# A recommender tower on eight cores: second top layer with batch rows on partitions, third layer as a product and a sum

**Profiler page.** One profiled execution on the slowest core, in us unless ns is written; L12 is line 12 of the kernel. 1 busy time (PEld: TensorE's weight loads), 2 busy tenths in 40 slices (PEclk: granted clock), 3 DMA queues, 4 the chain that ended last, 5 costly groups with the idle time before them and its releaser, 6 DMA issues.

```text
span 210.4 us, 2213 instructions; the slowest of 8 cores (203.5 to 210.4 us)
## 1 busy us (share of the span) xinstructions
PE 183.1 (87%) x746; PEld 131.8 (63%) x746; DVE 157.4 (75%) x147; ACT 86.9 (41%) x99; POOL 113.6 (54%) x67
## 2 busy tenths in 40 slices
PE   0963967594879589999999999999999999999966
PEld 0753766483654487555867546586677678688744
DVE  0202529454968999899999999989998999999320
ACT  2500371805020842073146045765553784664021
POOL 4773459776532551053400017779995998995000
PEclk9995799889999969999999999999999999999997
DMA  4433595131075319220006910000000000000000
GB/s 67 121 34 116 139 270 139 11 62 16 5 153 111 71 10 236 26 63 3 0 0 148 255 71 3 3 0 0 0 0 3 0 0 0 0 3 0 0 0 0
DMA packets 9606, 11.26 MB, mean 53 GB/s; under 512 B 6834, under 2 KB 7691, under 8 KB 9084
## 3 DMA queue, kind: packets, MB, share of 16 engines
q1 hardware_dynamic: 7610, 8.05, 16.6%
q10 hardware_dynamic: 706, 2.75, 4.5%
q0 software_dynamic: 1280, 0.33, 2.5%
HBM read 9.79 MB, written 0.29 MB: 48 GB/s over the span
## 4 chain that ended last, share of the span: by engine, by line
PE 71%; DMA 9%; issue 6%; ACT 4%; another core or an unknown queue 4%; DVE 4%; SPq 1%; DVEq 0%
PE z L604 28%; PE z L624 9%; PE z L615 9%; PE z L616 9%; DMA x_spread<-w2s 6%; PE right L569 5%; DMA prod<-w0b 3%; PE z L645 3%; PE z L635 2%; PE z L636 2%; DVE prod L745 2%; PE half_prod L674 2%; ACT hi L873 1%; ACT w_hi L929 1%
## 5 line engine op out<-in xcount | busy, mean ns | idle before, releaser
L513 POOL TENSOR_TENSOR lo<-prod,hi 128x1536 fp32r<-128x1536 f32 (+1 forms) x21 | 66.7, 3191 | 45.6 <-ACT hi L873 43.1
L745 DVE TENSOR_TENSOR prod<-x_spread,right 128x1536 f32<-128x1536 f32 (+1 forms) x53 | 79.8, 1537 | 10.8 <-issue 5.2
L604 PE MATMUL z<-prod,w_sb 128*128 128x512 f32 (+3 forms) x210 | 79.7, 514 | 2.9 <-DVE x_parts L791 1.6
L873 ACT CAST hi<-prod 128x1536 fp32r<-128x1536 f32 (+1 forms) x31 | 41.4, 1340 | 53.1 <-DVE prod L745 46.8
L505 POOL DMA_INDIRECT gathered<-table,idx x40 | 40.1, 1003 | 31.1 <-DMA gathered<-table,idx 22.5
L604 PEld LDWEIGHTS z<-prod,w_sb 128*128 128x128 f32 (+1 forms) x210 | 40.4, 197 | 25.5 <-issue 17.3
L615 PE MATMUL z<-hi,w_lo 128*128 128x512 f32 (+1 forms) x104 | 36.8, 365 | 3.3 <-ACT hi L873 2.4
L616 PE MATMUL z<-hi,w_hi 128*128 128x512 f32 (+1 forms) x104 | 36.1, 359 | 0.0
L569 PE MATMUL right<-x_parts,select 128*128 128x512 f32 (+3 forms) x75 | 28.8, 449 | 5.3 <-DVE prod L745 5.3
L624 PE MATMUL z<-lo,w_hi 128*128 128x512 f32 (+1 forms) x104 | 29.7, 404 | 0.0
L615 PEld LDWEIGHTS z<-hi,w_lo 128*128 128x128 f32 x104 | 20.8, 200 | 7.5 <-issue 4.7
(11 more groups left out here) (58 smaller groups left out, 113.7 us busy)
## 6 DMA issues: line engine op xcount, KB each, us to landing
x_spread<-x_dram SPq DMA_DIRECT2D x3, 1280.0 KB, 9.4
w_sb<-w1s ACTq DMA_DIRECT2D x2, 640.0 KB, 4.3
x_spread<-w2s ACTq DMA_DIRECT2D x1, 1280.0 KB, 11.8
wt_sb<-wt SPq DMA_DIRECT2D x2, 512.0 KB, 10.2
x_left<-x_rows SPq DMA_DIRECT2D x3, 234.0 KB
gathered<-table,idx POOLq DMA_INDIRECT x40, 5.0
x_rows<-gathered SPq DMA_DIRECT2D x40, 8.0 KB
x_spread<-x_dram SPq DMA_DIRECT2D x1, 640.0 KB, 11.3
```

The lines of the kernel that those rows point to most:

```text
L513: nc.gpsimd.tensor_tensor(lo[:, n % LOWS, 0:width], prod[:, FULL_NO[e] % RING, 0:width], hi[:, n % HIGHS, 0:width], ALU.subtract).then_inc ...
L604: mm = nc.tensor.matmul(bank(t, layer), w, prod[0:rows, FULL_NO[e] % RING, k * cols:(k + 1) * cols], **flags(step, k == 0, c == chunks[-1]))
L745: nc.vector.tensor_tensor(shaped(prod[0:rows, n % RING, 0:width], e), left, r, ALU.mult).then_inc(made, 1)
L873: nc.scalar.copy(hi[:, n % HIGHS, 0:width], prod[:, FULL_NO[e] % RING, 0:width]).then_inc(hi_made, 1)
```

**Starting point.**

| what | value |
|---|---|
| time, median of 3 runs | 215.84 us (209.9 to 235.67) |
| the profiled execution's own time | 212.74 us |
| its span on the slowest core (core 1) | 210.4 us |
| spans of the eight cores | 203.5 to 210.4 us |
| PE busy | 183.1 us, 87% |
| DVE busy | 157.4 us, 75% |
| ACT busy | 86.9 us, 41% |
| POOL busy | 113.6 us, 54% |
| ACT share of the chain that ended last | 4% |
| PE share of that chain | 71% |

**Computes.**

```python
e = stack([tbl_f[ids[:, f]] for f in range(39)], axis=1)        # (1024, 39, 16)
for idx, (W, b) in enumerate(params):                           # three layers
    z = relu(einsum('bhd,bkd,hks->bsd', x0, xk, W) + b[None, :, None])
    if idx != n_layers - 1:
        half = z.shape[1] // 2
        xk = z[:, :half, :]
        direct.append(z[:, half:, :])
    else:
        direct.append(z)
z = sum(concatenate(direct, axis=1), axis=-1)                   # (1024, 256)
h = concatenate([z, dense_ctx], axis=1)                         # (1024, 272)
h = maximum(h @ W_top1 + b_top1, 0.0)                           # (1024, 512)
h = maximum(h @ W_top2 + b_top2, 0.0)                           # (1024, 256)
y = h @ W_top3                                                  # (1024, 1)
```

**Patch.** The second top layer takes `h1` as the stationary operand and the weights as the moving one, so that batch rows lie on partitions and its 256 outputs in columns; its bias is a matmul of ones with a row, started ahead. The ReLU and the product with the third layer's weights are one VectorE operation, the sum another. Two matmuls with an identity from `selecting_sb` turn the column of sums into a row, in two halves, copied by ScalarE and VectorE, and stored as before. The third layer's weights are now loaded to all partitions, into the space of `gathered`. The last tile's third-layer eviction and sum are done in two halves. VectorE's wait for the biases moves to its beginning.

```diff
+        landed = gathered.rearrange("p n d -> p (n d)")
+        wt3_sb = landed[:, 0:TOP2]
+        bias2_sb = landed[0:1, TOP2:2 * TOP2]
+        ones = selecting_sb[0:1, 0:1].to_broadcast([1, BATCH])
...
-            sp.dma_start(wt3_sb[:], wt3).then_inc(top_landed, 16)
+            sp.dma_start(wt3_sb, wt3.to_broadcast([P, TOP2])).then_inc(top_landed, 16)
+            sp.dma_start(bias2_sb, bias2).then_inc(top_landed, 16)
...
             def top():
-                pe.wait_ge(direct2_summed, TILES)
+                h2_bank = half_prod[:, 0:TOP2]
+                pe.wait_ge(half_lo_made, len(IN_HALVES))
+                nc.tensor.matmul(h2_bank, ones, bias2_sb, start=True, stop=False)
+                pe.wait_ge(direct2_summed, TILES + 1)
                 for m in range(TOP1 // P):
                     mm = nc.tensor.matmul(top_h1(m), wt1_sb[:, 1, m * P:(m + 1) * P], pooled[:, 1, :],
                                           start=False, stop=(m % 2 == 1))
                     if m % 2 == 1:
                         mm.then_inc(h1_done, 1)
-                pe.wait_ge(half_lo_made, len(IN_HALVES))
                 for n, k in enumerate((0, 2, 1, 3)):
                     if k < 2:
                         pe.wait_ge(h1_act, k + 1)
                     else:
                         pe.wait_ge(h1_dve, k - 1)
-                    for m in range(TOP2 // P):
-                        mm = nc.tensor.matmul(half_prod[:, m * COLS:m * COLS + BATCH], wt2_sb[:, k, m * P:(m + 1) * P],
-                                              h1[:, k, :], start=(n == 0), stop=(n == TOP1 // P - 1))
-                        if n == TOP1 // P - 1:
-                            mm.then_inc(h2_done, 1)
-                for k in range(TOP2 // P):
-                    pe.wait_ge((h2_act, h2_dve)[k], 1)
-                    mm = nc.tensor.matmul(z[0][0:1, 0:BATCH], wt3_sb[:, k:k + 1], h2[:, k, :],
-                                          start=(k == 0), stop=(k == TOP2 // P - 1))
-                mm.then_inc(y_done, 1)
+                    mm = nc.tensor.matmul(h2_bank, h1[:, k, :], wt2_sb[:, k, :], start=False, stop=(n == TOP1 // P - 1))
+                mm.then_inc(h2_done, 1)
+
+                pe.wait_ge(y_summed, 1)
+                for k in range(2):
+                    rows = slice(k * HALF, (k + 1) * HALF)
+                    nc.tensor.matmul(z[k][0:1, 0:HALF], y[rows, :], selecting_sb[rows, 0:HALF],
+                                     start=True, stop=True).then_inc(y_done[k], 1)
...
+            def sum_last():
+                t, half = TILES - 1, cols_of(TILES - 1) // 2
+                for k in range(2):
+                    dve.wait_ge(left_z[2], t + 1 + k)
+                    rows = slice(FIRST_ROW[t] + k * ROWS[t] // 2, FIRST_ROW[t] + (k + 1) * ROWS[t] // 2)
+                    part = direct2[:, t % DIRECTS2, k * half:(k + 1) * half].rearrange("p (b d) -> p b d", d=DIM)
+                    nc.vector.tensor_reduce(pooled[:, 1, rows], part, AX.X, ALU.add).then_inc(direct2_summed, 1)
...
-            dve.wait_ge(bias_landed, 16)
             dve.wait_ge(h1_done, 2)
             for m in (2, 3):
                 relu(h1[:, m, :], top_h1(m), 3 + m, h1_dve)
-            dve.wait_ge(h2_done, 2)
-            relu(h2[:, 1, :], half_prod[:, COLS:COLS + BATCH], 3 + TOP1 // P + 1, h2_dve)
+            dve.wait_ge(h2_done, 1)
+            dve.wait_ge(top_landed, 64)
+            nc.vector.scalar_tensor_tensor(h2[:], half_prod[:, 0:TOP2], 0.0, wt3_sb, ALU.max, ALU.mult).then_inc(h2_weighted, 1)
+            dve.wait_ge(h2_weighted, 1)
+            nc.vector.tensor_reduce(y[:], h2[:], AX.X, ALU.add).then_inc(y_summed, 1)
+            dve.wait_ge(y_done[1], 1)
+            nc.vector.tensor_copy(y_row[:, HALF:BATCH], z[1][0:1, 0:HALF]).then_inc(y_dve, 1)
...
-                    nc.scalar.activation(direct2[:, t % DIRECTS2, 0:cols], zl, ACT.Relu, bias=b).then_inc(left_z[2], 1)
+                    many = 2 if t == TILES - 1 else 1
+                    for k in range(many):
+                        on = slice(k * cols // many, (k + 1) * cols // many)
+                        nc.scalar.activation(direct2[:, t % DIRECTS2, on], zl[:, on], ACT.Relu,
+                                             bias=b).then_inc(left_z[2], 1)
...
-            act.wait_ge(h2_done, 1)
-            col = 3 + TOP1 // P
-            nc.scalar.activation(h2[:, 0, :], half_prod[:, 0:BATCH], ACT.Relu,
-                                 bias=bias_sb[:, col:col + 1]).then_inc(h2_act, 1)
-            act.wait_ge(y_done, 1)
-            nc.scalar.copy(y[:], z[0][0:1, 0:BATCH]).then_inc(y_ready, 1)
+            act.wait_ge(y_done[0], 1)
+            nc.scalar.copy(y_row[:, 0:HALF], z[0][0:1, 0:HALF]).then_inc(y_ready, 1)
             act.wait_ge(y_ready, 1)
-            act.dma_start(out.rearrange("b o -> o b"), y[:]).then_inc(out_written, 16)
+            act.wait_ge(y_dve, 1)
+            act.dma_start(out.rearrange("b o -> o b"), y_row[:]).then_inc(out_written, 16)
```

More of the change, by code:

```diff
@@ L274, with build @@
                for layer in (1, 2)}
-def build(nc, table, ids_bases, selecting, w0a, w0b, w1s, w2, w2s, biases, dense_t, wt1, wt1d, wt2, wt3, out):
+def build(nc, table, ids_bases, selecting, w0a, w0b, w1s, w2, w2s, biases, dense_t, wt1, wt1d, wt2, wt3, bias2, out):
     ctx = ExitStack()
@@ L293, in build @@
         w_lo = [None] + [sb(f"w{layer}_lo", [P, CHUNKS, SIZE], F32R) for layer in (1, 2)]
-        bias_sb = sb("bias_sb", [P, 9])
+        bias_sb = sb("bias_sb", [P, 7])
         selecting_sb = sb("selecting_sb", [P, HALF + WRAPPED])
@@ L305, in build @@
         wt2_sb = sb("wt2_sb", [P, TOP1 // P, TOP2])
-        wt3_sb = sb("wt3_sb", [P, TOP2 // P])
         ids_sb = sb("ids_sb", [P, 2, FIRST_FETCH[TILES]], I32)
@@ L326, in build @@
         h1 = sb("h1", [P, TOP1 // P, BATCH])
-        h2 = sb("h2", [P, TOP2 // P, BATCH])
-        y = sb("y", [1, BATCH])
+        h2 = sb("h2", [P, TOP2])
+        y = sb("y", [P, 1])
+        y_row = sb("y_row", [1, BATCH])
+        landed = gathered.rearrange("p n d -> p (n d)")
+        wt3_sb = landed[:, 0:TOP2]
+        bias2_sb = landed[0:1, TOP2:2 * TOP2]
+        ones = selecting_sb[0:1, 0:1].to_broadcast([1, BATCH])
         w2_staged = x0_spread[:, 2].rearrange("p (c n) -> p c n", n=SIZE)
@@ L390, in build @@
         h2_done = sem("h2_done")
-        h2_act = sem("h2_act")
-        h2_dve = sem("h2_dve")
-        y_done = sem("y_done")
+        h2_weighted = sem("h2_weighted")
+        y_summed = sem("y_summed")
+        y_done = [sem(f"y_done{k}") for k in range(2)]
+        y_dve = sem("y_dve")
         y_ready = sem("y_ready")
@@ L648, in top1_ahead @@
             def top1_ahead():
-                pe.wait_ge(top_landed, 48)
+                pe.wait_ge(top_landed, 64)
                 pe.wait_ge(wt1d_ready, 1)
@@ L814, in _ @@
             dve.wait_ge(w0_summed, 1)
+            dve.wait_ge(bias_landed, 16)
             waiting = None
@@ L856, in _ @@
                 if LAST_OF[t, 2] + SUM_LAG >= len(ENTRIES):
-                    sum_direct2(t)
-            dve.wait_ge(bias_landed, 16)
+                    if t == TILES - 1:
+                        sum_last()
+                    else:
+                        sum_direct2(t)
             dve.wait_ge(h1_done, 2)
@@ L1072 @@
         "biases": np.concatenate([columns(v) for v in (given["L0_rec_b0"], swap(given["L0_rec_b1"], 0),
-                                                       given["L0_rec_b2"], given["b_top1"], given["b_top2"])], 1),
+                                                       given["L0_rec_b2"], given["b_top1"])], 1),
         "wt1": np.stack([np.concatenate([t1[HALF:2 * HALF], t1[:HALF]]), t1[P:2 * P]], 1),
@@ L1076 @@
         "wt2": given["W_top2"].reshape(TOP1 // P, P, TOP2).transpose(1, 0, 2),
-        "wt3": given["W_top3"].reshape(TOP2 // P, P).T,
+        "wt3": given["W_top3"].reshape(1, TOP2),
+        "bias2": given["b_top2"].reshape(1, TOP2),
     }
```

**Estimate beforehand.** Only the ScalarE, VectorE and TensorE chain behind the last product was taken to count: +0.2 us at full clock, -1.5 to +0.5 us on the slowest core. From 212.74 us profiled, it expected 212.3 us, range 208.8 to 217.5 us.

**After the run.** Change in run time: +1.7%.

The changed kernel took 218.37 us (median of 7 runs, 212.42 to 230.18); the kernel before, in the same executions, 214.23 us. Both medians hold executions in which some cores ran at a lower clock; with those left out of both, the ratio is 1.0167, with a 95% interval of 1.0094 to 1.024. In a second comparison, with 12 executions of the changed kernel, it was 1.0068 (1.0035 to 1.0101). So the change makes the kernel slower, by about 1.4 us where it was measured best (0.7 to 2.1 us by the interval).

A forecast was written before the change was run, and what follows sets the result against it.

The forecast's parts named there:

- no change within 2%: Whole kernel: time stays within 2% of before, chance 0.89; faster 0.06, slower 0.05.
- Everything up to the last accumulation: Part before the last accumulation into z, some 200 us: unchanged instructions and order, leaving only about 3 us to trade.
- The end of the kernel costs 0.2 us more on a core at the full clock: Behind the last product: chain 0.3 us longer, halves turn 1.4 into about 1.3 us, net +0.2 us.
- Eight passes of 256 columns: Second layer on TensorE: about 0.215 us each, 1.72 us together, replacing 16 passes of 128 columns at 2.07 us.
- The product and the sum on VectorE: Behind the second layer: 0.42 us each, estimated for 256 columns from 0.70 us for 512.
- the small matmuls: Two small matmuls behind the sum, before the copy: 0.50 us together.
- the chain: From the second layer's first pass to the end of the copy: 3.41 us against 3.13 us, 0.3 us more.
- Halving the eviction and the sum: Last eviction and sum split in halves: 1.4 us becomes about 1.3 us.
- The slowest core runs its second layer at half clock and may gain 1.4 us: Second layer at clock 0.50: if the clock stays up, passes win about 1.7 us, core ends 1.4 us earlier.
- the bias matmul in the wait, or the shorter wait: Ahead of the second layer: may keep the slowest core's clock up; at half clock eight passes cost 3.44 us, winning nothing.
- The range: Whole kernel: 208.8 to 217.5 us around 212.3 us; earlier runs lay between 209.9 and 235.67 us.

**Why the prediction was wrong.**

The prediction gave 212.3 us, 208.8 to 217.5, and no change within 2%. The median was 218.37 us, and the kernel became slower, by 1.0068 times where it was measured best and 1.0167 at first; both stay under 2%. The main cause of the slowdown lies outside all that the prediction summed: the change moved tiles in the on-chip memory, and TensorE's passes over them came more slowly, 0.89 us on every core.

*"Everything up to the last accumulation, some 200 us, keeps its instructions and its order, so only about 3 us can be traded."* This is the step that failed. Instructions and order were kept, but the change made one small tile shorter and dropped another, and all tiles behind them moved by 32 or 64 bytes. In the part that TensorE bounds, the stretch from its 440th to its 706th weight load (some 126 to 195 us into the span) took 68.51 us before and 69.40 us after on every core, because passes of 512 columns came every 0.231 or 0.236 us instead of mostly every 0.227 us. This is shown from both sides. The change with unused words that put the tiles back took 68.51 us for the stretch and 0.9996 (0.9956 to 1.0036) of the time before; the kernel before, with its old top layers but its tiles at the new addresses, took 69.40 us and 1.0066 (1.0024 to 1.0107); the change itself, measured again, 69.40 us and 1.0068 (1.0035 to 1.0101). The addresses are the main cause of the measured loss, with 0.89 of some 1.4 us; the rest lies within the interval, which goes down to 0.7 us. The stretch is the sharper evidence of the two: the kernel before with `hi` and all behind it 64 bytes higher had a ratio of 1.007 (1.003 to 1.011) with only 0.21 us in the stretch, and what cost them the rest is open.

*The end of the kernel costs 0.2 us more on a core at the full clock.* The sum came out, 6.04 us against 5.86 us from the last eviction to the last copy, 0.18 us, but partly by luck, as errors in it cancel. Eight passes of 256 columns were priced at 1.72 us and their group took 2.01 us: most started 0.216 us apart as expected, but the second started 0.32 us behind the first, and the last took 0.38 us from its start to its end. The product and the sum on VectorE took 0.43 us each (0.42 forecast), the small matmuls 0.33 us (0.50 forecast). From the first of these passes to the end of the copy the chain grew from 3.14 to 3.52 us, 0.38 us, where 0.3 us were forecast. Halving the eviction and the sum saved 0.12 us (1.30 us after, 1.42 us before; 0.1 forecast). And the passes now begin 0.01 us behind the first layer's last one instead of 0.10 us, which was not in the sum.

*The slowest core runs its second layer at half clock and may gain 1.4 us.* In the profile before, one core had the lower clock of 0.50 in the second layer and took 7.35 us for the end of the kernel where the other seven took 5.87 or 5.88 us (unrounded; core 0's 5.86 us above is from rounded rows). Each of the five profiles with the old top layers has exactly one core of eight with so long an end (7.21 to 7.49 us); the three profiles with the new ones have none among 24 cores (6.04 or 6.05 us on each). Such a core has 7.35 - 6.04 = 1.3 us less to do in the new end (1.4 forecast), but it was the slowest of the eight in only two of the five profiles, and every core lost 0.89 us elsewhere. Averaged over cores the old end takes 5.87 + 5/40 x 1.46 = 6.05 us, so the two ends cost the same, which fits the ratio of 0.9996 with the addresses put back. That the bias matmul in the wait, or the shorter wait, keeps the clock up is argued, not shown: no run took either away, and if 5 cores in 40 is the rate, none of 24 comes up by chance about once in 25 times.

*The range.* The median of 218.37 us lies 0.9 us above it and 6.1 us above the forecast, of which the addresses explain 0.9 us. Most of the distance is scatter between executions, which the range allowed too little for: the seven executions behind that median ran from 212.42 to 230.18 us, in the 218.37 us one a single core took 216.3 us and the other seven 204.1 to 208.7 us, and the times before had run up to 235.67 us. With 12 executions the same kernel had a median of 211.52 us. The first ratio of 1.0167 is 3.5 us, of which the address effect explains 0.9 us; in the second comparison 1.4 us were measured and 0.9 us explained. What the first comparison had beyond that was not found again, and it is open whether it was scatter. In its profile the eight cores were in the mean already 1.4 us behind at a VectorE operation some 77 us into the span; in the second profile of the same kernel they were 0.4 us ahead there. The start of that operation lies between 75.3 and 80.7 us on the eight cores before, and between 76.2 and 81.1 us after.

The Trainium skill, SBUF — State Buffer, section "SBUF: two separate sides", says that on the engine side only a port pair shared by VectorE and GpSimd causes contention, and that TensorE never waits on anyone. The trace agrees as far as idle time goes: TensorE has none from 130 to 190 us. Yet its passes come more slowly with nothing changed except addresses, 0.2335 against 0.2292 us, so a busy TensorE is not always one at the same pace. No run tested whether another engine's accesses have a part in it. The same page, "Operand start alignment", states which start addresses are legal and says that this is "about legality, not speed"; all addresses here are multiples of 32 bytes and legal, and the time of the stretch differs by 1.3% between the two placements (69.40 against 68.51 us).

**What to carry to other kernels.**

Before putting a small difference down to the instructions that a diff changes, compare the spacing of the instructions that it does not change; if passes in an untouched stretch are a few nanoseconds apart from before, compare the addresses of the tiles. A kernel that resizes or drops a small tile moves all that lie behind it, so judge it with unused words that keep them in place. For a program on eight cores whose slowest core scatters by some microseconds, a stretch that one engine bounds, measured on each core, tells 0.2 us, where the time of the slowest core told apart 1.4 us (1.0068) but not 0.7 us (1.0031).

**What the runs showed of the hardware.**

- The rate of TensorE's passes depends on where tiles lie in the on-chip memory. The same stretch, weight loads 440 to 706, took 68.51 us (before), 68.33 (front tiles 32 bytes lower), 68.72 (`hi` and behind 64 bytes higher), 68.95 (all from `ids_sb` 64 bytes higher) and 69.40 us (front 32 and back 64 bytes lower). Each of these holds on all eight cores within 0.06 us, and 68.51 and 69.40 us came back to the hundredth in two kernels each, with different top layers.
- No simple rule of one pass's operand addresses was found. Passes with unmoved operands changed too (0.235 to 0.227 us), and the spacings lie between 0.225 and 0.237 us. One pass repeats closely: its spacing is the same within 0.001 us on all eight cores for 201 of the 216 spacings of this size before, and 196 of 216 after. What sets it is left open.
- Passes of 256 columns went the other way: in the first 126 us their mean spacing fell from 0.119 to 0.116 us at the new addresses. No gain in time was seen: weight loads 300 to 440, just ahead of the stretch, took 33.4 to 33.5 us in the mean of eight cores in all eight profiles.
